# Second normalization of a tile: row sums from the writing pass, a squared pass for the variance, rounding by two ScalarE passes

**Trace summary.** The page is one execution under the profiler, slowest core; times in us unless marked ns, Lnnn a source line. Parts: engine busy times, 40 slices in busy tenths (PEclk is TensorE's granted clock), DMA queues, the critical chain, the costliest instruction groups (busy, mean ns, idle before and its releaser), DMA issues.

```text
span 1250.5 us, 26029 instructions; the slowest of 8 cores (1239.6 to 1250.5 us)
## 1 busy us (share of the span) xinstructions
PE 1109.9 (89%) x8474; PEld 845.3 (68%) x8474; DVE 856.5 (68%) x1551; ACT 741.0 (59%) x1179; POOL 227.2 (18%) x392
## 2 busy tenths in 40 slices
PE   2986899999999999999997647899898989898977
PEld 0555688888889888888886435566565656565533
DVE  4216636464556758586746999989798989798940
ACT  4127546667553736556333766868585868586841
POOL 0015002111024535454420110000010101000111
PEclk9989799999999999999999888989898999898989
DMA  8458677968636886858394010201202020301012
GB/s 255 157 172 270 228 234 206 294 191 298 194 116 165 249 211 193 284 186 273 123 220 142 36 52 2 61 2 43 51 20 75 18 77 18 77 18 51 18 68 84
DMA packets 86958, 169.74 MB, mean 136 GB/s; under 512 B 33452, under 2 KB 50511, under 8 KB 86824
## 3 DMA queue, kind: packets, MB, share of 16 engines
q1 hardware_dynamic: 79184, 146.61, 39.9%
q10 hardware_dynamic: 7640, 21.47, 4.8%
HBM read 132.12 MB, written 29.64 MB: 129 GB/s over the span
## 4 chain that ended last, share of the span: by engine, by line
PE 54%; DVE 15%; issue 12%; ACT 11%; DMA 5%; SPq 1%; POOL 1%; DVEq 1%; ACTq 0%; POOLq 0%
PE ps_a L615 13%; PE ps_a L616 13%; PE ps_a L617 13%; PE ps_o L664 5%; PE ps_m L683 4%; DVE hpre L1019 4%; ACT sc_a L1297 3%; DVE sc_a L1000 2%; DMA o_t<-r_hbm 2%; ACT hq_b L1319 2%; DVE sc_a L1008 2%; DVE rmax L1063 1%; ACT hact L1308 1%; DVE hq_i L1046 1%; PE ps_tr L521 1%
## 5 line engine op out<-in xcount | busy, mean ns | idle before, releaser
L683 PE MATMUL ps_m<-r1qg,w1q 128*128 128x258 bf16 x2048 | 267.0, 287 | 35.5 <-DVE hpre L1019 35.5
L683 PEld LDWEIGHTS ps_m<-r1qg,w1q 128*128 128x128 fp8e4 x2048 | 208.0, 102 | 96.7 <-issue 42.7
L664 PE MATMUL ps_o<-w2q,hq_b 128*128 128x512 fp8e4 x1024 | 240.8, 383 | 1.6 <-ACT hq_b L1319 1.6
L1297 ACT ACTIVATE sc_a<-hpre,s_convb,s_cw 128x256 f32<-128x256 f32 x256 | 139.0, 590 | 84.2 <-DVE hpre L1019 82.0
L664 PEld LDWEIGHTS ps_o<-w2q,hq_b 128*128 128x128 bf16 x1024 | 101.3, 99 | 104.7 <-issue 6.7
L615 PE MATMUL ps_a<-X_hi,Win_hi 128*128 128x256 bf16 (+1 forms) x512 | 140.2, 274 | 23.0 <-DVE Win_lo L751 23.0
L615 PE MATMUL ps_a<-pB_h,WD_hi 128*128 128x256 bf16 (+1 forms) x512 | 141.2, 276 | 10.8 <-DVE WD_lo L751 10.3
L615 PE MATMUL ps_a<-X_hi,Wout_hi 128*128 128x256 bf16 (+1 forms) x512 | 140.2, 274 | 3.8 <-DVE X_lo L974 2.5
L616 PE MATMUL ps_a<-pB_l,WD_hi 128*128 128x256 bf16 (+1 forms) x512 | 141.6, 276 | 0.0
L617 PE MATMUL ps_a<-pB_h,WD_lo 128*128 128x256 bf16 (+1 forms) x512 | 141.2, 276 | 0.0
L616 PE MATMUL ps_a<-X_lo,Win_hi 128*128 128x256 bf16 (+1 forms) x512 | 140.6, 275 | 0.0
(11 more groups left out here) (142 smaller groups left out, 1929.2 us busy)
## 6 DMA issues: line engine op xcount, KB each, us to landing
stream<-w1t_f SPq DMA_DIRECT2D x64, 512.0 KB, 6.9
stream<-w2t_f SPq DMA_DIRECT2D x64, 512.0 KB, 5.3
stream<-xo_fm SPq DMA_DIRECT2D x16, 520.0 KB, 5.9
stream<-xq_fm SPq DMA_DIRECT2D x16, 520.0 KB, 4.7
xtm<-x_tm ACTq DMA_DIRECT2D x16, 512.0 KB
r_hbm<-ab ACTq DMA_DIRECT2D x16, 512.0 KB
o_t<-r_hbm SPq DMA_DIRECT2D x16, 512.0 KB, 4.0
out_tm<-o_t SPq DMA_DIRECT2D x16, 512.0 KB, 2.8
```

The source lines that it names most:

```text
L664: mm = pe.matmul(ps_o[:, nh * 512:(nh + 1) * 512], hq_b[g % 2][:, c * GW + si * 128:c * GW + si * 128 + 128], w2q[:, c * H + nh * 512:c * ...
L683: mm = pe.matmul(ps_m1[n % 2][:, i * 512:i * 512 + HW], w1q[:, c * DH + m * 128:c * DH + m * 128 + 128], r1qg[L % 2][:, c * RQW + 1:c * RQ ...
L1297: a.activation(sc_a[n % 2][:, i * GW:(i + 1) * GW], hpre[n % 2][:, i * HW + 1:i * HW + 1 + GW], AF.Identity, bias=s_convb[:, m:m + 1], sca ...
```

**Old kernel.**

- median of 3 runs: 1249.48 us (1247.48 to 1251.56)
- profiled execution: 1252.01 us, span of its slowest core 1250.5 us
- TensorE busy: 1109.9 us (89%)
- VectorE busy: 856.5 us (68%)
- ScalarE busy: 741.0 us (59%)
- GpSimd busy: 227.2 us (18%)
- chain that ended last: TensorE 54%, VectorE 15%, issue 12%, ScalarE 11%, DMA 5%

**Reference program.**

```python
# x: (4, 4096, 1024)
x = _layernorm(x + attn(x))        # attn: xp = x@W_in; gated scan; tanh(.. + xp@W_D) @ W_out + xp;
                                   # then its own layernorm with gamma and beta
x = _layernorm(x + ffn(x))

def act_quant(x):                  # first step of ffn, on each row of its input
    scale = 127.0 / jnp.clip(jnp.max(jnp.abs(x), axis=-1, keepdims=True), 1e-05)
    return jnp.clip(jnp.round(x * scale), -128, 127) / scale

def ffn(x):                        # 1024 -> 4096, depthwise conv, silu, 4096 -> 1024
    h = bit_linear(x, w1)          # act_quant(x) times ternary weights
    h = silu(depthwise_conv1d(h))
    return bit_linear(h, w2)
```

**Modification.** In the second layernorm of a tile, VectorE's bn_stats, bn_aggr and the subtract-and-scale into int16 go. The row sum comes from the pass that writes t_s (accum_out), the sum of squares from a new ScalarE Square pass of t_s minus the mean. The quantized values are made by two ScalarE passes: the normalized row in ab times the scale plus 1.5 * 2^23 into t_s (float32), then minus that constant into q_b (bf16); before, one ScalarE pass turned the int16 into bf16. GpSimd's small column operations are regrouped, 11 for each tile in place of 12. VectorE's reuse of t_s for the next tile now waits for the last ScalarE pass of a tile, where it waited for the second of three. A constant column s_rnd is set at the start.

```diff
+ROUND = 1.5 * 2.0 ** 23
...
-    LV, LA, LG = 11, 3, 12
+    LV, LA, LG = 7, 5, 11
...
             if t >= 1:
-                v.wait_ge(lad_a, LA * (t - 1) + 2)
+                v.wait_ge(lad_a, LA * t)
             v.scalar_tensor_tensor(t_s[0:e, :], ps_tr[0:e, :], mv[0][0:e, 0:1],
                                    s_gamb[0:e, :], OP.subtract, OP.mult).then_inc(lad_v, 1)
         t = tile_piece(slot, 3)
@@ -883,35 +888,18 @@
             v.wait_ge(lad_v, b + 4)
             v.wait_ge(lad_g, LG * t + 3)
             v.scalar_tensor_tensor(t_s[0:e, :], t_s[0:e, :], lc[0:e, 1:2], xtm[0:e, :],
-                                   OP.mult, OP.add).then_inc(lad_v, 1)
-        t = tile_piece(slot, 4)
-        if t is not None:
-            e, b = tile_rows(t), LV * t
-            v.wait_ge(lad_v, b + 5)
-            for h in range(2):
-                v.bn_stats(bst[1][0:e, h * 6:(h + 1) * 6], t_s[0:e, h * 512:(h + 1) * 512]
-                           ).then_inc(lad_v, 1)
-            v.wait_ge(lad_v, b + 7)
-            v.bn_aggr(mv[1][0:e, :], bst[1][0:e, :].rearrange("p (c s) -> p c s", c=2)
-                      ).then_inc(lad_v, 1)
+                                   OP.mult, OP.add, accum_out=lc[0:e, 12:13]
+                                   ).then_inc(lad_v, 1)
         t = tile_piece(slot, 7)
         if t is not None:
             e = tile_rows(t)
-            v.wait_ge(lad_a, LA * t + 1)
+            v.wait_ge(lad_a, LA * t + 2)
             v.tensor_reduce(lc[0:e, 6:7], ab[0:e, :], AX, OP.max).then_inc(lad_v, 1)
...
-        t = tile_piece(slot, 9)
-        if t is not None:
-            e = tile_rows(t)
-            v.wait_ge(lad_g, LG * t + 12)
-            if t >= 1:
-                v.wait_ge(lad_a, LA * t)
-            v.tensor_scalar(q_i[0:e, :], t_s[0:e, :], mv[1][0:e, 0:1], lc[0:e, 11:12],
-                            OP.subtract, OP.mult).then_inc(lad_v, 1)
 
...
+        t = tile_piece(slot, 5)
+        if t is not None:
+            e = tile_rows(t)
+            a.wait_ge(lad_g, LG * t + 4)
+            if t >= 1:
+                a.wait_ge(r1_st, 16 * t)
+            a.activation(ab[0:e, :], t_s[0:e, :], AF.Square, bias=lc[0:e, 4:5],
+                         accum_out=lc[0:e, 13:14]).then_inc(lad_a, 1)
         t = tile_piece(slot, 6)
         if t is not None:
             e = tile_rows(t)
-            a.wait_ge(lad_g, LG * t + 6)
-            if t >= 1:
-                a.wait_ge(r1_st, 16 * t)
+            a.wait_ge(lad_a, LA * t + 1)
             a.activation(ab[0:e, :], t_s[0:e, :], AF.Abs, bias=lc[0:e, 4:5]
                          ).then_inc(lad_a, 1)
         t = tile_piece(slot, 8)
         if t is not None:
             e = tile_rows(t)
-            a.wait_ge(lad_v, LV * t + 9)
+            a.wait_ge(lad_v, LV * t + 6)
             a.wait_ge(lad_g, LG * t + 7)
             a.activation(ab[0:e, :], t_s[0:e, :], AF.Identity, bias=lc[0:e, 5:6],
                          scale=lc[0:e, 3:4]).then_inc(lad_a, 1)
-            a.wait_ge(lad_a, LA * t + 2)
+            a.wait_ge(lad_a, LA * t + 3)
             a.dma_start(out=r1_hbm[t * 128:t * 128 + e, :], in_=ab[0:e, :]
                         ).then_inc(r1_st, 16)
+        t = tile_piece(slot, 9)
+        if t is not None:
+            e = tile_rows(t)
+            a.wait_ge(lad_g, LG * t + 11)
+            a.wait_ge(lad_a, LA * t + 3)
+            a.activation(t_s[0:e, :], ab[0:e, :], AF.Identity, bias=s_rnd[0:e, 0:1],
+                         scale=lc[0:e, 10:11]).then_inc(lad_a, 1)
         t = tile_piece(slot, 10)
         if t is not None:
             e = tile_rows(t)
-            a.wait_ge(lad_v, LV * t + 11)
+            a.wait_ge(lad_a, LA * t + 4)
             a.wait_ge(r1q_st, 16 * (t + 1))
-            a.activation(q_b[0:e, :], q_i[0:e, :], AF.Copy).then_inc(lad_a, 1)
+            a.activation(q_b[0:e, :], t_s[0:e, :], AF.Identity, bias=s_rnd[0:e, 1:2]
+                         ).then_inc(lad_a, 1)
             a.wait_ge(lad_a, LA * (t + 1))
             a.dma_start(out=r1q_hbm[t * 128:t * 128 + e, :], in_=q_b[0:e, :]
                         ).then_inc(r1q_st, 16)
...
-        t = tile_piece(slot, 5)
+        t = tile_piece(slot, 4)
+        if t is not None:
+            e = tile_rows(t)
+            gp.wait_ge(lad_v, LV * t + 5)
+            gp.tensor_scalar(lc[0:e, 4:5], lc[0:e, 12:13], -1.0 / H, None, OP.mult
+                             ).then_inc(lad_g, 1)
+        t = tile_piece(slot, 6)
         if t is not None:
             e, b = tile_rows(t), LG * t
-            gp.wait_ge(lad_v, LV * t + 8)
-            gp.tensor_scalar(lc[0:e, 2:3], mv[1][0:e, 1:2], EPS, None, OP.add
+            gp.wait_ge(lad_a, LA * t + 1)
+            gp.tensor_scalar(lc[0:e, 2:3], lc[0:e, 13:14], 1.0 / H, EPS, OP.mult, OP.add
                              ).then_inc(lad_g, 1)
-            gp.wait_ge(lad_g, b + 4)
+            gp.wait_ge(lad_g, b + 5)
             gp.tensor_tensor(lc[0:e, 3:4], lc[0:e, 2:3], s_mhalf[0:e, :], op=OP.pow
-                             ).then_inc(lad_g, 1)
-            gp.tensor_scalar(lc[0:e, 4:5], mv[1][0:e, 0:1], -1.0, None, OP.mult
                              ).then_inc(lad_g, 1)
             gp.wait_ge(lad_g, b + 6)
             gp.tensor_tensor(lc[0:e, 5:6], lc[0:e, 4:5], lc[0:e, 3:4], op=OP.mult
@@ -1409,7 +1416,7 @@
         t = tile_piece(slot, 7)
         if t is not None:
             e, b = tile_rows(t), LG * t
-            gp.wait_ge(lad_v, LV * t + 9)
+            gp.wait_ge(lad_v, LV * t + 6)
             gp.tensor_tensor(lc[0:e, 7:8], lc[0:e, 6:7], lc[0:e, 3:4], op=OP.mult
                              ).then_inc(lad_g, 1)
             gp.wait_ge(lad_g, b + 8)
@@ -1420,12 +1427,9 @@
                              ).then_inc(lad_g, 1)
         t = tile_piece(slot, 8)
         if t is not None:
-            e, b = tile_rows(t), LG * t
-            gp.wait_ge(lad_v, LV * t + 10)
-            gp.tensor_tensor(lc[0:e, 10:11], lc[0:e, 9:10], lc[0:e, 3:4], op=OP.mult
-                             ).then_inc(lad_g, 1)
-            gp.wait_ge(lad_g, b + 11)
-            gp.tensor_tensor(lc[0:e, 11:12], lc[0:e, 10:11], s_qm127[0:e, t:t + 1],
+            e = tile_rows(t)
+            gp.wait_ge(lad_v, LV * t + 7)
+            gp.tensor_tensor(lc[0:e, 10:11], lc[0:e, 9:10], s_qm127[0:e, t:t + 1],
                              op=OP.mult).then_inc(lad_g, 1)
 
```

More of the change, by code:

```diff
@@ L210, in build_nc @@
     s_mhalf = at("small", "s_mhalf", [128, 1])
+    s_rnd = at("small", "s_rnd", [128, 2])
     acol = [at("small", f"acol{i}", [128, 8]) for i in range(2)]
@@ L254, in build_nc @@
     ab = at("ladder", "ab", [128, H])
-    q_i = at("ladder", "q_i", [128, H], I16)
     q_b = at("ladder", "q_b", [128, H], BF16)
@@ L330, in build_nc @@
     pad_v = sem("pad_v")
+    rnd_v = sem("rnd_v")
     fin_v = sem("fin_v")
@@ L796, in dve_start @@
         v.memset(s_mhalf[:], -0.5).then_inc(setup_v, 1)
+        v.memset(s_rnd[:, 0:1], ROUND).then_inc(rnd_v, 1)
+        v.memset(s_rnd[:, 1:2], -ROUND).then_inc(rnd_v, 1)
         v.memset(ab[:, 0:8 * GM], 0.0).then_inc(setup_v, 1)
@@ L1284, in act_stage_b @@
         a.wait_ge(pad_v, 1)
+        a.wait_ge(rnd_v, 2)
         a.dma_start(out=r1q_hbm[EXT:EXTP, :], in_=q_b[0:EXTP - EXT, :]
```

**Forecast.** The prediction took TensorE to be the limit in the attention stage and VectorE at the start of the feed-forward stage; 1249.5 - 5.6 + 1 gave about 1245 us, range 1239 to 1252.

**After the run.** About level: a run takes 0.46% less time than it did.

The changed kernel takes 1243.37 us (median of 5 runs, 1242.63 to 1244.62) against 1249.48 us before; the ratio is 0.9954 with a 95% interval of 0.9942 to 0.9965, so about 6 us are gained.

What follows compares the result with a forecast made beforehand.

Steps and rivals of the forecast that it cites:

- The term for the feed-forward stage (5.6 us): First 29 steps of the feed-forward stage, three tiles: 6.2 us leave VectorE, 0.6 us come back, net 5.6 us gained.
- 6.2 us of statistics and int16 passes: Three feed-forward tiles: statistics passes (3.8 us in all) and the int16 rounding pass (2.4 us) leave VectorE.
- 0.6 us for the sum: Three feed-forward tiles: summing in the pass that writes t_s returns at most 0.2 us a tile to VectorE, 0.6 in all.
- That ScalarE has room in the feed-forward stage: Start of the feed-forward stage: ScalarE gets two further passes per tile, 1.2 us each, with 6.6 us of 20 free.
- 1 us for ScalarE: Attention stage: ScalarE's squared and rounding passes delay the chain to X_lo, a loss of about 1 us.
- VectorE work taken away there is mostly slack: Attention stage: TensorE is busy 99.94 of 100 us and VectorE 67, so removing VectorE work there gains little.
- A busy VectorE of 67 us in 100: Attention stage before the change: VectorE's busy time, from which the prediction took its work there as mostly slack.
- The feared outcome: Attention stage: TensorE waits one 1.2 us ScalarE pass for each of fourteen tiles, 17 us, about 1261 us; chance of slower 0.12.

**Why the prediction was right.**

**The main cause.** The kernel gained 6 us because VectorE, which paces the first two layers of the feed-forward stage, lost work there for the three tiles that are normalized in that stretch. (A layer is 16 steps of that stage; they are counted from 0, as are the 8 groups of the attention stage.) With that work alone put back as unused instructions the kernel took 1248.88 us, ratio to the kernel before 1.0013 (1.0004 to 1.0023), and layers 0 and 1 took 57.9 and 69.8 us again, against 53.9 and 67.9 in the changed kernel and 58.0 and 69.8 before. All the rest of the change is still in that kernel, and by itself it gains nothing.

**The term for the feed-forward stage (5.6 us) was nearly right in size, by small errors that partly cancel.** The prediction counted 6.2 us of statistics and int16 passes and left out the aggregate steps (3 x 205 ns = 0.6 us); it allowed 0.6 us for the sum, which took 3 x 83 ns = 0.25 us. Both errors made the term too small: off VectorE came 6.8 - 0.25 = 6.5 us. Against them stands that not all of it reached the end, which the prediction took for granted: the two layers became shorter by 6.0. (By the runs, taking the work back out is worth 0.59%, some 7 us.) The difference lies in layer 1: two tiles' int16 passes and one tile's statistics and aggregate, 2 x 0.80 + 2 x 0.68 + 0.2 = 3.2 us of work, left VectorE there, and it gave 1.9 us. What VectorE waited for in layer 1, on the slowest core of each kernel (727 to 797 us before, 721 to 788 us in the changed kernel; what waited, for what: us in total, times, longest), before:

```profile
DVE hpre L1019 <- PE ps_m L683: 2.3, 1, 2.3
DVE hq_i L1046 <- PE ps_s L723: 1.4, 1, 1.4
```

and in the changed kernel:

```profile
DVE hpre L1007 <- PE ps_m L686: 2.1, 1, 2.1
DVE hq_i L1034 <- PE ps_s L726: 1.4, 1, 1.4
DVE sc_a L988 <- ACT sc_a L1300: 0.5, 1, 0.5
```

The last wait is new. On every core of the changed kernel VectorE waits once, 0.45 to 0.48 us, for the ScalarE pass that starts the convolution (sc_a); on no core does it do so in the kernel before or with the added ScalarE passes cut to one column. The median over the cores of the two waits for TensorE went from 3.1 to 3.7 us, but single cores had 2.8 to 3.7 already before, so this part is not settled. The rest is in the sum: the records of neighbouring instructions overlap, and the time in which VectorE was occupied in layer 1 fell by 2.8 us, not by 3.2.

**That ScalarE has room in the feed-forward stage held nearly, and only for what was added.** The prediction put the price of its two added passes there at nothing. With VectorE's old load and ScalarE's new one, the first two layers were within 0.2 us of the kernel before; beside VectorE's lighter load the added passes cost 0.7 us, 0.46 of it the new wait. Two further passes per tile, doubling the addition, made them 2.9 us longer.

**The attention stage: the sum was near, the reason given was not.** The prediction took VectorE's work there for slack and charged 1 us for ScalarE. The kernel with VectorE's work put back in the feed-forward stage differs from the kernel before in the attention stage's swap and in ScalarE's passes, which are nearly free in the feed-forward stage; it came out 0.13% slower (0.04 to 0.23%), 1.6 us, so the 1 us is about right. The pair of profiled executions shows the attention stage 2.3 us shorter instead, with the execution of before above its median; the sign of this small remainder is not settled. On the four cores of before that had no late group the stage took 659.5 us, against 660.0 in the mean of the changed kernel. What failed is "VectorE work taken away there is mostly slack", which holds only while ScalarE carries its old load. With the added ScalarE passes cut to one column, the removed VectorE work was worth 0.5 to 2.1 us of groups 3 to 6 (0.5 against those four cores of before, 2.1 against all eight). Beside ScalarE's new load it is no slack: with the work put back for the fourteen attention tiles the kernel lost the whole gain (1249.47 us, ratio 1.0008), the attention stage going from 659.6 to 664.5 us with TensorE waiting for X_lo and pB_l, the low halves of its inputs. TensorE waits for a low half that VectorE computes from a high half that ScalarE computes, so the two delays can add up on one chain; the waits of VectorE for X_hi and of TensorE for X_lo show the chain, but that it is the only reason is not shown. Both engines' changes in the attention stage were worth a few microseconds each, with opposite signs, and nearly cancel: that the sum came near is in part luck. A busy VectorE of 67 us in 100 could not show this.

**The feared outcome, one ScalarE pass of wait for each tile, did not come.** Beside the lighter VectorE the added passes cost 0.8 us in groups 3 to 6 of the attention stage and 0.7 us in layer 1 (measured by cutting them to one column). The room is small, though: with two unused passes more for each tile the kernel took 1258.57 us.

**What to carry to other kernels.**

Price a move of work between engines stage by stage: the same passes were worth about 6 of their 6.5 us where their engine was busy 99%, and almost nothing, net of the other engine's added passes, where TensorE was. Two helpers with free time of their own are not free together when one feeds the other within a slot; read their load in the slots ahead of the hand-over, not their share of the stage. To find what removed work was worth, put it back as unused work in one stage at a time, and remember that the price found is the one beside the other engine's new load.

**What the runs showed of the hardware.**

A subtraction of VectorE took longer when GpSimd worked on a large tile at the same time. Its line in the changed kernel, 190 to 300 us, without casts of GpSimd:

```profile
L962 DVE TENSOR_TENSOR X_lo<-yf,X_hi 128x256 bf16<-128x256 f32 x16 | 6.8, 427 | 18.0 <-ACT X_hi L1281 17.8
```

and 400 to 600 us, with 54 casts and six additions:

```profile
L1448 POOL CAST tb<-tk 128x1024 fp8e4<-128x1024 int16 x54 | 63.3, 1172 | 82.5 <-DVE tk L912 56.2 <-DMA w1q_hbm<-tb 22.4 <-DMA w2q_hbm<-tb 3.9
...
L962 DVE TENSOR_TENSOR X_lo<-yf,X_hi 128x256 bf16<-128x256 f32 x24 | 17.5, 727 | 5.3 <-ACT X_hi L1281 5.2
...
L1387 POOL TENSOR_TENSOR xtm<-xtm,s_betb 128x1024 f32<-128x1024 f32 x6 | 14.1, 2356 | 0.0
```

In the kernel before, 400 to 600 us:

```profile
L974 DVE TENSOR_TENSOR X_lo<-yf,X_hi 128x256 bf16<-128x256 f32 x24 | 12.7, 528 | 0.0
```

Sorted by record over the attention stage of the slowest core, the 12 X_lo passes of the changed kernel that overlap a cast take 0.84 us in the mean, three that overlap an addition 0.45, 1.17 and 2.11, and the 49 others 0.42. In the kernel before 7 overlap a cast (0.81 us), none an addition, and the 57 others take 0.42. So part of what VectorE saved in the attention stage was lost to the casts and additions that its passes now fall on; that this is the reason for the small net there is argued, not tested. The Trainium skill, in "SBUF — State Buffer", section "Who interferes with whom", says that a VectorE instruction with two SBUF inputs contends with a GpSimd instruction that reads SBUF; the trace agrees, with 0.84 us beside a cast against 0.42 us alone.

The int16 rounding pass of the kernel before was dearer in the attention stage than in the feed-forward stage, 1743 against 799 ns. Its line from 400 to 600 us:

```profile
L913 DVE TENSOR_SCALAR q_i<-t_s,mv,lc 128x1024 int16<-128x1024 f32 x6 | 10.5, 1743 | 5.8 <-POOL lc L1428 5.8
```

Of the fourteen passes of that stage on the slowest core, the ten that overlap GpSimd's addition of 2.4 us take 2.17 us in the mean (1.06 to 2.76), and the four that overlap a cast take 0.81, as alone: for this pass the long times go with the addition and not with the cast.

ScalarE's passes of 1024 elements fall into steps by what their operands are: 1040 ns for an unused squared pass without a column operand (in the kernel with two more ScalarE passes), 1133 with one (squared pass, second rounding pass), and 1226 to 1231 with two (first rounding pass); writing out the sum of the squared pass is an instruction of its own of 186 ns. The Trainium skill, in "ScalarE: Activation LUTs", section "What ACT_TABLE_LOAD costs", gives about 93 ns for each column operand; the traces agree, with 93 and 93 to 98 ns.
